# Grouping slot rows by four tiles, and a third hop whose sum comes out transposed, in a two-layer graph network kernel

**Profiler page.** How to read it: one execution, slowest core, us unless ns; L and a number is a source line. 1 busy time by engine, 2 the same in 40 slices (tenths; PEclk the granted TensorE clock), 3 DMA queues, 4 the chain that set the end, 5 groups by cost and what they waited for, 6 DMA issues and landing times. The chain is left out here.

```text
span 4569.3 us, 75967 instructions
## 1 busy us (share of the span) xinstructions
PE 3670.6 (80%) x17758; PEld 2901.2 (63%) x17758; DVE 2389.9 (52%) x11049; ACT 1989.8 (44%) x5298; POOL 2402.5 (53%) x2373
## 2 busy tenths in 40 slices
PE   3777667748856766676669999899799799999998
PEld 2233355646645555555547777688688688888887
DVE  4888400035543344554547777688688334343433
ACT  0055443424423332222226666699699333333332
POOL 0775444766647747767600000366566466666664
PEclk9899899979979987787779999999899899999999
DMA  4034899959958876555448888899799333333332
GB/s 124 10 44 119 249 397 391 311 159 273 274 159 214 223 204 171 165 160 166 112 133 281 283 283 281 268 350 350 232 296 297 109 114 114 115 114 115 114 116 81
DMA packets 549689, 910.85 MB, mean 199 GB/s; under 512 B 108353, under 2 KB 398576, under 8 KB 549354
## 3 DMA queue, kind: packets, MB, share of 16 engines
q1 hardware_dynamic: 439594, 682.98, 46.4%
q0 software_dynamic: 107424, 223.06, 17.5%
q10 hardware_dynamic: 2352, 1.21, 0.1%
HBM read 603.61 MB, written 349.88 MB: 209 GB/s over the span
## 5 line engine op out<-in xcount | busy, mean ns | idle before, releaser
L1924 PE MATMUL h_pz<-l1w,h_xT 128*128 128x256 f32 x3136 | 723.9, 384 | 1.5 <-issue 1.5
L1215 PE MATMUL a_ps<-a_xs,a_mw 128*128 128x257 f32 x1176 | 448.3, 468 | 335.3 <-issue 160.1
L1924 PEld LDWEIGHTS h_pz<-l1w,h_xT 128*128 128x128 f32 x3136 | 580.2, 190 | 86.6 <-issue 1.9
L1784 POOL DMA_INDIRECT h_xs<-z_rows,other x196 | 195.7, 999 | 731.0 <-DVE h_xs L1994 633.5
L745 PEld LDWEIGHTS a_pg<-a_ty 128*128 128x128 f32 x2352 | 503.2, 215 | 101.7 <-ACT a_ty L922 4.1
L745 PE MATMUL a_pg<-a_ty 128*128 128x260 f32 (+1 forms) x2352 | 552.4, 362 | 3.1 <-ACT a_ty L922 3.1
L829 POOL DMA_INDIRECT a_xs<-l_rows,idx x392 | 406.2, 1036 | 152.4 <-issue 102.9
L1784 POOL DMA_INDIRECT h_xs<-hop,idxh x392 | 397.0, 1013 | 169.0 <-PE h_ps L1943 89.6
L1215 PEld LDWEIGHTS a_ps<-a_xs,a_mw 128*128 128x128 f32 x1176 | 205.0, 218 | 406.7 <-issue 193.5
L1491 PE MATMUL z_pz<-hmap,z_xT 128*128 128x256 f32 x1568 | 421.2, 391 | 24.9 <-ACT z_xT L1541 24.0
L1706 PE MATMUL n_pz<-l1w,n_zT 128*128 128x256 f32 x1568 | 405.0, 381 | 0.0
(11 more groups left out here) (461 smaller groups left out, 7982.9 us busy)
## 6 DMA issues: line engine op xcount, KB each, us to landing
g_xr<-in_xw SPq DMA_DIRECT2D x98, 556.0 KB
l_rows<-g_xr SPq DMA_DIRECT2D x98, 556.0 KB
l_rows<-a_ty SPq DMA_DIRECT2D x392, 139.0 KB
z_hin<-l_rows SPq DMA_DIRECT2D x98, 556.0 KB
z_rows<-z_o SPq DMA_DIRECT2D x98, 520.0 KB
n_zin<-z_rows SPq DMA_DIRECT2D x98, 520.0 KB
a_xd<-l_rows SPq DMA_DIRECT2D x392, 128.5 KB
z_xin<-in_x SPq DMA_DIRECT2D x98, 512.0 KB
```

Source lines behind the costliest of these rows:

```text
L1215: pe.matmul(ps[u % NPS][:, 0:W1], mw[:, u % RING, :], xs[:, r, 0:W1], start=True, stop=True).then_inc(ps_ready, 1)
L1784: pool.indirect_dma_start(xs[:, r, :], None, table_of, bass.IndirectOffsetOnAxis(ap=idx[:, u:u + 1], axis=0), bounds_check=top, oob_is_err ...
L1924: last = pe.matmul(pz[u % 2][:], xT[:, r, c, :], kept_w[c // 2][:, c % 2, :], start=(c == 0), stop=(c == 7))
```

**Old kernel.**

| | before |
|---|---|
| median time of 3 runs | 4568.07 us (4563.59 to 4572.88) |
| profiled execution, its own time | 4571.06 us |
| its span | 4569.3 us, mean granted TensorE clock 0.927 |
| TensorE matmul busy | 3670.6 us (80%) |
| VectorE busy | 2389.9 us (52%) |
| ScalarE busy | 1989.8 us (44%) |
| GpSimd busy | 2402.5 us (53%) |
| DMA | 549689 packets, 910.85 MB, mean 199 GB/s |

**Task.**

```python
# N = 50000 nodes, 256 features, 25000 edges sorted by dst (dst = N * u**2, so many repeat), all float32
h = x
for W, b, g, be in layer0:                 # three GCN convolutions with degree norm and self loops
    h = bn(segment_sum((h @ W)[src] * norm[:, None], dst, N) + b, g, be)
x = layernorm(x + h)
def spmm(v):                               # layer 1, gathers at dst and sums at src
    return segment_sum(edge_weight[:, None] * v[dst], src, N)
h1 = spmm(x); h2 = spmm(h1); h3 = spmm(h2)
x = layernorm(x + x @ K0.T + h1 @ K1.T + h2 @ K2.T + h3 @ K3.T)
```

**Change tried.** Slot arrays in DRAM (own rows, the rows of the first two passes, the first two hops) are laid out so that one partition holds four neighbouring rows of DRAM, one from each of four tiles, and are loaded and stored four tiles to a transfer. Slot numbers are computed for that layout. Own rows get a 257th column. The border rows go by small transfers into the SBUF arrays `fr` and `lr` instead of to DRAM and back. In the gram stage GpSimd issues a gather and a scatter by turns. In the third hop the sum is computed transposed, into the columns of `xT` that the product reads, and the ends of each tile are copied by VectorE to `ends`.

```diff
 # rank block and gram stage
-        xown = dram("own_rows", (NSLOT, F))
+        xown = dram("own_rows", (NSLOT, F + 1))
-                    own = xown.rearrange("(u p) f -> u p f", p=P)
+                    own = xown.rearrange("(g p q) f -> g p (q f)", p=P, q=4)
...
-                            while kept < ET - OWN_RANK and kept < 2 * g - 4:
+                            while kept < OWN_GROUPS and (4 * kept + 9) * GROUPS < (ET - OWN_RANK) * g:
                                 keep_own(kept)
                                 kept += 1
...
-                        for u in range(ET - OWN_RANK):
-                            if u >= R7:
-                                pool.wait_ge(own_put[u % R7], 16 * (u // R7))
-                            pool.indirect_dma_start(xo[:, u % R7, :], None, d["x"], ...
-                        run_beside(pool, records, 0, REC_GRAM)
+                        records.begin(pool)
+                        for u in range(REC_GRAM):
+                            if u < ET - OWN_RANK:
+                                if u >= 12 and u % 4 == 0:
+                                    pool.wait_ge(own_put[u // 4 % 3], 16 * (u // 12))
+                                pool.indirect_dma_start(xo[:, u % 12, 0:F], None, d["x"], ...
+                            records.pool(pool, u)
                         records.end(pool, REC_GRAM)
 # a_pass
-                            sp.dma_start(dest[u], ty[:, u % R7, 1, :]).then_inc(stored[u % R7], 16)
+                            sp.dma_start(dest[g], ty[:, 1, 4 * b:4 * b + 4, :].rearrange("p q f -> p (q f)")).then_inc(stored[b], 16)
...
-                            sp.dma_start(xd[:, r, 0:F if k == 1 else W1], prev[u]).then_inc(self_in[r], 16)
+                            sp.dma_start(xd[:, 4 * b:4 * b + 4, :].rearrange("p q f -> p (q f)"), prev[g]).then_inc(self_in[b], 16)
...
-                            act.dma_start(edges[0, u:u + 1, 0:W1], ty[0:1, r, 0, 0:W1]).then_inc(rows_out[r], 16)
-                            act.dma_start(edges[1, u:u + 1, 0:W1], ty[P - 1:P, r, 0, 0:W1]).then_inc(rows_out[r], 16)
+                            act.dma_start(fr[q:q + 1, b, :], ty[0:1, 0, r, 0:W1]).then_inc(rows_out[r], 16)
+                            act.dma_start(lr[q:q + 1, b, :], ty[P - 1:P, 0, r, 0:W1]).then_inc(rows_out[r], 16)
...
-                        v.memset(xd[:], 1.0).then_inc(init, 1)
 # hops 1 and 2
-                                sp.dma_start(dest[u], h[:, u % R7, :]).then_inc(stored[u % R7], 16)
+                                sp.dma_start(dest[g], h[:, b:b + 4, :].rearrange("p q f -> p (q f)")).then_inc(stored[g % 3], 16)
+
+                            def boundary(u):
                                 sp.wait_ge(h_ready, u + 1)
+                                sp.dma_start(fr[u % H2:u % H2 + 1, u // H2, :], h[0:1, u % 12, :]).then_inc(rows_out[u % 12], 16)
+                                sp.dma_start(lr[u % H2:u % H2 + 1, u // H2, :], h[P - 1:P, u % 12, :]).then_inc(rows_out[u % 12], 16)
...
-                            by_tile = to.rearrange("(h q p) f -> p q h f", h=2, p=P)
-                            for p, t in ((0, fr), (P - 1, lr)):
-                                sp.dma_start(t[:], by_tile[p]).then_inc(s_in, 16)
 # hop 3
+                                nc.scalar.activation(xT[:, u % RING, 6:8, :], ps[u % RING][:].rearrange("p (c j) -> p c j", c=2), ACT.Copy).then_inc(h_ready, 1)
...
-                            nc.scalar.activation(xT[:, u % RING, 4:8, :], pT[1][:], ACT.Copy).then_inc(xb_ready, 1)
+                            nc.scalar.activation(xT[:, u % RING, 4:6, :], pT[1][:, 0:2, :], ACT.Copy).then_inc(xb_ready, 1)
...
-                            pe.wait_ge(h_ready, u + 1)
-                            for c in range(2):
-                                last = pe.transpose(pT[1][:, 2 + c, :], h[:, u % R7, P * c:P * c + P], ident[:])
...
-                            pe.matmul(ps[r][:], mw[:, r, :], xs[:, u % R7, 0:F], start=True, stop=True).then_inc(ps_ready, 1)
+                                for c in range(2):
+                                    last = pe.matmul(ps[r][:, P * c:P * c + P], xs[:, u % R7, P * c:P * c + P], mw[:, r, :], start=True, stop=True)
+                                last.then_inc(ps_ready, 1)
...
+                        def keep_ends(u):
+                            dve.wait_ge(h_ready, u + 1)
+                            v.tensor_copy(ends[:, :, :, u], xT[:, u % RING, 6:8, 0:P:P - 1]).then_inc(ends_done, 1)
```

More of the change, by code:

```diff
@@ L35 @@
 OWN_FROM = 130
-OWN_RANK = 70
+OWN_RANK = 68
 REC_GRAM = 130
@@ L112, in build_program @@
         sy = sb("sy", [H2, 2, 2, XH])
-        shop = [sb(f"shop{k}", [H2, 2, F]) for k in (1, 2, 3)]
+        shop = [sb(f"shop{k}", [H2, 2, F]) for k in (1, 2)]
         nonU = sb("nonU", [P, NT])
@@ L248, in _, with keep_own @@
                             sp.dma_start(t[:], a).then_inc(loaded, 16)
-                        def keep_own(u):
-                            sp.wait_ge(own_got[u % R7], 16 * (u // R7) + 16)
-                            sp.dma_start(own[u], xo[:, u % R7, :]).then_inc(own_put[u % R7], 16)
+                        def keep_own(g):
+                            b = g % 3
+                            sp.wait_ge(own_got[b], 64 * (g // 3) + 64)
+                            sp.dma_start(own[g], xo[:, 4 * b:4 * b + 4, :].rearrange("p q f -> p (q f)")).then_inc(own_put[b], 16)
+                        if own_rows:
+                            sp.wait_ge(marked, 1)
                         for u in range(ET):
-                            if own_rows and u >= OWN_FROM and u - OWN_FROM < OWN_RANK:
-                                keep_own(u - OWN_FROM)
+                            if own_rows and u >= OWN_FROM and (u - OWN_FROM) % 4 == 3:
+                                keep_own((u - OWN_FROM) // 4)
                             if u >= RING:
@@ L260, in _ @@
                         if own_rows:
[L261 to L264, removed]
+                            for g in range((ET - OWN_FROM) // 4, OWN_RANK // 4):
+                                keep_own(g)
+                            for b in range(3):
+                                sp.wait_ge(own_put[b], 16 * len(range(b, OWN_RANK // 4, 3)))
                     @block.tensor
@@ L639, in node_gram_block @@
                 x_in, stored = sems("g_in", B), sems("g_st", B)
-                own_got, own_put = sems("g_og", R7), sems("g_op", R7)
+                own_got, own_put, marked = sems("g_og", 3), sems("g_op", 3), sem("g_marked")
+                OWN_GROUPS = (ET - OWN_RANK) // 4
                 records = edge_scatter("zs")
-                own = xown.rearrange("(u p) f -> u p f", p=P)
+                own = xown.rearrange("(g p q) f -> g p (q f)", p=P, q=4)
                 xg = d["xw"].rearrange("(s p q) f -> s p (q f)", p=P, q=4)
@@ L654, in store, with keep_own @@
                             sp.dma_start(hg[g], xr[:, g % B].rearrange(free)).then_inc(stored[g % B], 16)
-                        def keep_own(u):
-                            sp.wait_ge(own_got[u % R7], 16 * (u // R7) + 16)
-                            sp.dma_start(own[OWN_RANK + u], xo[:, u % R7, :]).then_inc(own_put[u % R7], 16)
+                        def keep_own(i):
+                            b = i % 3
+                            sp.wait_ge(own_got[b], 64 * (i // 3) + 64)
+                            sp.dma_start(own[OWN_RANK // 4 + i], xo[:, 4 * b:4 * b + 4, :].rearrange("p q f -> p (q f)")).then_inc(own_put[b], 16)
                         kept = 0
+                        sp.wait_ge(marked, 1)
                         for g in range(GROUPS):
@@ L672, in _ @@
                         store(GROUPS - 1)
-                        for u in range(kept, ET - OWN_RANK):
-                            keep_own(u)
+                        for i in range(kept, OWN_GROUPS):
+                            keep_own(i)
                         for b in range(B):
                             sp.wait_ge(stored[b], 16 * len(range(b, GROUPS, B)))
-                        for r in range(R7):
-                            sp.wait_ge(own_put[r], 16 * ((ET - OWN_RANK) // R7))
+                        for b in range(3):
+                            sp.wait_ge(own_put[b], 16 * len(range(b, OWN_GROUPS, 3)))
                     @block.gpsimd
@@ L782, in a_pass @@
                 gram_done, keep_done, out = s("gram"), s("keep"), s("out")
-                got, self_in, stored, rows_out = [sems(f"a{k}_{x}", R7) for x in ("got", "self", "st", "fl")]
+                got, self_in = sems(f"a{k}_got", R7), sems(f"a{k}_self", GB)
+                stored, rows_out = sems(f"a{k}_st", RT if k == 3 else GB), sems(f"a{k}_fl", RT)
                 if k == 3:
@@ L839, in _ @@
                         pool.wait_ge(s_y, 5 if k == 3 else 4)
-                        for r in range(R7):
-                            pool.wait_ge(stored[r], 16 * n7)
+                        for b in range(RT if k == 3 else GB):
```

(124 more changed lines are left out.)

195 lines of the change are left out of this document (106 added, 89 removed).

**Estimate beforehand.** It took TensorE to bound the hops, DMA the first pass, GpSimd's transfers the gram tail and later passes. Terms -42, -42, -12, -3, -8 and +2 (third hop's tail) sum to -105: 4463 us, range 4415 to 4515.

**Effect.** New time over old: 1.0192, so slower.

| | before | after |
|---|---|---|
| median time | 4565.83 us (4 runs, 4558.70 to 4572.88) | 4654.31 us (4 runs, 4641.37 to 4663.01) |
| ratio after to before | | 1.0192 (95% interval 1.0160 to 1.0223): 1.9% slower, clear of the noise |
| profiled execution: own time, span, clock | 4571.06, 4569.3 us, 0.927 | 4648.51, 4646.7 us, 0.918 |
| DMA | 549689 packets, 910.85 MB | 402124 packets, 913.19 MB |

I forecast 4463 us (4415 to 4515). The stages' starts can be read from the first operation of each on VectorE. The next two fences are the clearing of the hops' buffer, in the kernel before and in the changed one: number of times, duration in ns (least, median, most), first and last start in us. The first row has the starts of the first and the third hop, the second row that of the second hop.

What follows compares the result with a forecast made beforehand.

Steps and rivals of the forecast that it cites:

- hops' ends: Ends of hops one and two: TensorE waits 10.1 us in all for border rows read back from DRAM; -8 us.
- the middle of the hops: Hops one and two: TensorE-bound in the middle, so grouping their stores gives nothing.
- Third hop: Third hop, TensorE alone: two transposes dropped, sum in four 128-wide passes; net 0.2 us less per tile, about -42 us.
- the forecast's slower way: Gathers' waits stall gram loads; third hop's short passes take 0.76 instead of 0.44 us, +20 us: 4590 us; slower 0.03.
- Gram stage: End of gram stage: sending sorted records between gathers removes a tail of some 40 us at almost no DMA cost; -42 us.
- The stall that the forecast feared: Gram stage: gathers' four-tile waits in SyncE's one queue, ahead of the gram loads, stall them; part of the 4590 us case.
- First pass: First pass, DMA engines at 0.92: rows of 4 KB instead of 1 KB make own loads and stores cheaper; -12 us.
- Second and third pass: Second and third pass: mostly paced by GpSimd's indirect transfers; -3 us together, with the dropped memsets.

**Why the prediction was wrong.**

- **The main cause: the border rows sent straight into SBUF made SyncE's queue the limit of the first two hops, which cost 155 us.** The forecast had these transfers only as a gain at the hops' ends (two read-backs saved, 8 us), and called the middle of the hops bound by TensorE, so that nothing put beside it could cost. The step that failed is this last one: it priced the new transfers at nothing and did not add up SyncE's queue. A one-row transfer between two SBUF arrays mostly holds the queue 0.50 to 0.59 us (some near the large transfers 0.6 to 1.4), one into DRAM mostly 0.21 to 0.25. Eight of them and three large transfers a round of four tiles took 7.74 us, against the 6.06 us that TensorE needs. The hops went from 328.7 and 327.6 us to 409.5 and 401.3. With the rows sent to DRAM again, same queue, same number, everything else as changed, the hops took 330.3 and 329.9 us and the kernel 4497.84 us instead of 4654.31: faster than before the change (ratio 0.9844), and inside the forecast's range of 4415 to 4515 us. With only one of the two rows direct the round was 6.65 us and the hops 353.9 and 345.4; with three more stores a round they took 450.1 and 443.4, at a round of 8.71.
- The Trainium skill, page "DMA: Bandwidth & Descriptors", section "Issuing engines are not separate DMA queues", says that the sequencer's time to initiate a DMA is usually small relative to the DMA itself. That is not so for these rows: 0.5 us and more to issue 1 KB, and in these hops the initiating alone set the pace.
- **The hops' ends: the gain did not come.** The forecast took the 10.1 us that TensorE waited there for the read-back as saved, -8 us. In the changed kernel TensorE is idle for 8.7 and 9.3 us before it takes up the border rows of the first two hops, against 5.1 and 5.0 us before.
- **Third hop: right in mechanism, too small in size.** The forecast was 0.2 us a tile from two transposes less, -42 us; a tile went from 4.86 to 4.56 us, 0.30 x 196 = 59 us, and the stage from 994.8 to 938.3. The two transposes were priced rightly: from start to start they took 0.22 us. The four short passes with twice the weight loads took 0.45 us where the two 256-wide ones had taken 0.44, and not the 0.76 of their loads' pace, as the forecast's slower way had feared. The term that was missing is the joint of the transposes and the product, which takes 0.10 us a tile less than before (mean of some 100 tiles). That gain was luck, since the forecast had no term for it, and what held the joint before is not known.
- **Gram stage: the tail went, but was paid back in the loop.** The forecast took the tail of 40 us with idle DMA engines for a gain and the records for nearly free beside the gathers. In the changed kernel the records' tail is gone, but the loop's end moved from 924.3 to 951.1 us, so 9 us were left of 42. The step that failed is that the records cost almost nothing there: before, mostly 375 to 409 GB/s flowed while rows were gathered and about 305 when the gathers were done; with gathers and records by turns, the loop ran at 330 to 343 throughout. With gathers first and records after, the rest as changed, the rate was 375 and then 305 again, the loop ended about 20 us earlier, and the stage all the same 10.5 us later (4 to 11, by the spread of the traces with turns). Why the mixture by turns moves less, no run here shows. The stall that the forecast feared, SyncE waiting for gathers ahead of the gram loads, did not come: between 520 and 920 us its queue waited 88.8 us for gathers before the change and not at all after.
- **First pass: right direction, twice the size.** -25 us against -12 forecast. Before, it ran at a DMA share of 0.92 and 274 GB/s; after, at 0.94 and 304. With its border rows again through DRAM it took 301.7 us, another 13 less. So the term was mis-sized threefold: the rest of the change is worth 38 us there, and the direct rows, which the forecast priced at nothing, take 13 back.
- **Second and third pass.** The forecast was -3 us for both. The second gained 8 us, and 6 more with its border rows through DRAM. The third with the dense block lost 21. Up to the dense block's first load it took 638.5 us before the change and 659.8 after; with its border rows to DRAM again it took 656.6, which lies within the 654.8 to 666.6 of the kernels that keep the direct rows. So they are not shown to cost anything there. What costs the 21 us was not tried; the two buffers of four tiles there instead of seven single ones, and the bursts of 556 KB beside GpSimd's gathers, are candidates and no more.
- **The sum of the rest.** Without the first two hops the forecast was -97 us and the measured change -77. That these are near each other is luck: the gram stage missed by 33 us, the third pass by more than 20, and the first pass and the third hop gained 29 more than forecast.

**What to carry to other kernels.**

Before adding small transfers to a queue, add up what the queue issues in one round, at durations from the trace for the same source and destination, and compare it with the round of the busiest engine: an engine at 100% protects nothing if the queue that feeds it grows past its pace. Price an issue in its place, not alone, since its neighbour on the queue changes it (0.44 against 0.23 us here). A small transfer that leaves DRAM out is not cheaper to issue for that: here it was dearer, 0.59 against 0.25 us.

**What the runs showed of the hardware.**

The direct rows are also cut up. DMA packets of the middle 200 us of the first hop, in the changed kernel and in the one with the rows to DRAM:

```profile
DMA packets 22163, 53.61 MB, mean 268 GB/s; under 512 B 9271, under 2 KB 9271, under 8 KB 22139
...
h_xs<-z_rows,other POOLq DMA_INDIRECT x102
h_fr<-h_h SPq DMA_DIRECT2D x100, 1.0 KB
```

```profile
DMA packets 21078, 70.09 MB, mean 350 GB/s; under 512 B 3950, under 2 KB 4214, under 8 KB 21049
...
edge_rows<-h_h SPq DMA_DIRECT2D x264, 1.0 KB
h_xs<-z_rows,other POOLq DMA_INDIRECT x132
```

The second has 4214 - 3950 = 264 packets between 512 B and 2 KB, one for each of its 264 rows; the first has none of that size. If each of its other transfers carries 16 small packets (26 + 26 + 25 + 102 = 179, so 2864), its 200 direct rows have 9271 - 2864 = 6407, about 32 each: 16 pieces of 64 B and 16 that complete them, by this count (`h_lr`'s 100 transfers are not shown). The sizes in the trace bear it out: 3218 packets of 64 B in these 200 us, and none in the other kernel. The Trainium skill, same page, section "Why a DMA increments its semaphore by 16 and not by 1", says that software can split a contiguous row over as many engines as divide it, up to 16; the 256-word rows here fit that. In the first pass, whose rows have 257 words, the ScalarE queue's transfers have two packets each (577 packets for 289), 1028 B and the one that completes them, as with the rows into DRAM; yet an issue takes 0.57 us there too, against 0.20 for the same rows into DRAM before the change. So, for these rows out of SBUF, the long issue comes with the destination in SBUF, not with the cutting up. Why it does, no run here shows.
